# One more second-round expert through ScalarE and GpSimd, and the transposes of the first maxima behind a late product

## The chip, the cores and the metric

The kernel runs on one core of one Trainium2 chip. The metric is device time in microseconds (us) of that core, median over runs; lower is better.

Engines are named as in the profile: PE is TensorE's matrix multiply and PEld its weight load, DVE is VectorE, ACT is ScalarE, POOL is GpSimd, SP issues the DMAs.

## What is computed

The input x is [8, 512, 128]. Two layers follow each other; each computes `x = x + s * silu(g)`, where s is a kind of attention and g a mixture of experts, both over the layer-normed x. The change touches the first layer's expert part alone, and the order of one step of its attention:

```python
for _ in range(2):                       # the two rounds (LOOPS)
    zn = rmsnorm(z, norm_w)
    combine = combine_weights(zn)        # router, [tokens, 8]
    h = silu(einsum('td,efd->tef', zn, w1))   # 8 experts, hidden size 256
    y = einsum('tef,edf->ted', h, w2)
    z = z + einsum('ted,te->td', y, combine)
```

The attention of the same layer has 16 heads of size 8 and a softmax over 512 keys. The second layer (a cumulative phase memory, an MLP and eight experts of its own) is not changed; its work for one batch element is spread over the first layer's work of the next one.

## The kernel before

The outer loop runs over 8 batch elements `b`, 512 tokens each, held as 4 tiles of 128. In each, every engine walks through 35 points `q`: 16 chunks `c` of the first round (q 0 to 15), three points between the rounds (q 16 to 18), 16 chunks of the second round (q 19 to 34). A chunk is one [128 x 512] piece of the hidden layer: PE makes it with three matmuls (L419, L420, L423), ACT applies silu (L909, `hid`), and after every odd chunk from the third on PE makes one expert's output y from two pieces (`expert`, 16 matmuls, L624). After the last chunk the eighth expert's y follows, behind the first scores of the softmax.

Who adds an expert's y to z is set by `ACT_EXPERTS`, 6 in both rounds. For experts 0 to 5, ACT scales y by the router's weight into `part_y` (`weighted`, four instructions at L893) and POOL adds that to z (`accumulate`, L988). For experts 6 and 7, DVE does scaling and addition at once, straight from PSUM, in four instructions each (`shares`, L1428). `shares` waits for all of POOL's additions (`za_ok`) first. When z is complete (`z_ok`), PE may use the two banks of `ps_u` for the softmax's value products (`values`, L733), POOL copies z for the gate (L1063), and DVE takes the second maxima apart (`negated_maxima(1)`, L1412 to L1415), which PE transposes into `mpt` (`shift_rows`, L384) right after the first value product.

All u, y, and some small results of PE take turns in the two banks of `ps_u` in the order of the list `x_order`; `bank_free` waits for whoever reads the result two places earlier in that list.

The softmax needs maxima first: 32 units of scores (`unit`, L640) lie among the points (`UNIT_AT`), DVE reduces each (`max_of`, L1403). After 16 units `negated_maxima(0)` (at q 19, DVE) makes `mp`, PE transposes it at chunk `MPT_C` = 2 of the second round (q 21, `shift_rows(0)`), ACT copies it to `mpt` before the next silu (L907), and SP sends it out and back.

The second layer's steps of the element before are placed at points by hand tables, one for each engine (`PE_AT`, `ACT_AT`, `DVE_AT`, `POOL_AT`) and run by `late`. At q 21 PE has one, the product of expert 5 of the second layer (L514, the "late product"); `late` comes after the point's units. The statistics of the next element are made at q 34 (`NEXT_AT`): on DVE `next_stats`, on POOL `next_scale` (L945, L946), which stands in POOL's queue at that point.

After the points comes the softmax proper: 16 steps v, each with two pairs of scores (L656), two exponentials on ACT (L925), and eight value matmuls (L733), with the next element's first steps between them. The wait of PE in front of the first value product is this:

```python
if g >= 2:
    e.wait_ge(w.o_ok, of.o_ok + g - 1)
else:
    e.wait_ge(w.z_ok, of.z_ok + (E0 - ACT_EXPERTS) * NT * LOOPS)
```

## Time and profile before

| what | value |
|---|---|
| median of 3 runs | 1208.18 us (1205.13 to 1209.09) |
| the profiled execution's own time | 1202.3 us |
| its span in the trace | 1200.2 us |
| granted TensorE clock, mean | 0.988 |
| PE busy | 1098.3 us, 92% |
| DVE busy | 862.7 us, 72% |
| ACT busy | 774.1 us, 65% |
| POOL busy | 413.9 us, 34% |

The span is the traced part of the profiled execution; the 2.1 us around it belong to its own time. "Busy" is the time in which an engine has an instruction under way. In rows of the timeline the first number is the start in us from the start of the span, the second the length; "x16" says that 16 instructions were merged in the row; the square bracket tells how long the engine stood idle before it, and who ended that.

### The profile page before, as it was taken

Reading aid. Unit: us, or ns where it says so; the run is one execution under the profiler, and the core shown is the slowest. Engines: PE = TensorE matmul, PEld = TensorE weight load, DVE = VectorE, ACT = ScalarE, POOL = GpSimd, SP = SyncE. Lnnn points to the kernel's source line nnn. Section 1 sums busy time; section 2 is a strip of 40 time slices with the busy share of each in tenths; the row PEclk is TensorE's granted clock in tenths of the full one; section 3 lists DMA queues with packets and bytes.
Section 4 is the critical chain, followed back from the end, with each engine's and each line's share of the span. In section 5 each row is a group of like instructions: output and inputs, shape, how many; then the busy total and the mean of one; then the engine's idle time right before and its main releaser. Section 6 shows DMA issues by size and latency. Waiting matters only on the chain.

```text
span 1200.2 us, 19100 instructions
## 1 busy us (share of the span) xinstructions
PE 1098.3 (92%) x7002; PEld 713.2 (59%) x7002; DVE 862.7 (72%) x1903; ACT 774.1 (65%) x1450; POOL 413.9 (34%) x347
## 2 busy tenths in 40 slices
PE   5889999999999999999999999999999999999867
PEld 4654466744767357762767536674476835776246
DVE  8776589665996579864886758966599657985165
ACT  3537776576755866568664777657675586756945
POOL 4212153520543234521535115352064422452043
PEclk9989999999999999999999999999999999999979
DMA  5100200002000110001100020000200011000000
GB/s 213 41 2 2 82 10 3 1 25 68 10 2 1 53 48 1 2 11 61 31 1 3 11 81 10 3 1 25 68 10 3 1 47 46 1 2 11 2 1 9
DMA packets 21572, 30.10 MB, mean 25 GB/s; under 512 B 2628, under 2 KB 17349, under 8 KB 21221
## 3 DMA queue, kind: packets, MB, share of 16 engines
q1 hardware_dynamic: 21480, 28.89, 7.5%
q8 instruction: 56, 0.92, 0.3%
q14 instruction: 36, 0.29, 0.1%
HBM read 20.07 MB, written 8.81 MB: 24 GB/s over the span
## 4 chain that ended last, share of the span: by engine, by line
PE 62%; ACT 19%; DVE 13%; issue 3%; POOL 2%; ACTq 0%; POOLq 0%; DVEq 0%
PE ps_u L624 16%; ACT probs L925 8%; PE ps_u L733 6%; PE ps_u L419 5%; PE ps_s L640 4%; PE ps_s L656 4%; PE ps_u L423 3%; PE ps_u L420 3%; DVE smax L1403 3%; PE ps_m L384 3%; ACT part_y L893 2%; PE ps_m L560 2%; PE ps_y L560 2%; DVE z L1428 2%; DVE inv L1346 2%
## 5 line engine op out<-in xcount | busy, mean ns | idle before, releaser
L1403 DVE TENSOR_REDUCE smax<-ps_s 128x2 f32<-128x1024 f32 x256 | 305.5, 1218 | 52.1 <-PE ps_s L640 49.5
L925 ACT ACTIVATE probs<-ps_s 128x1024 f32<-128x1024 f32 x256 | 245.5, 1025 | 42.5 <-PE ps_s L656 42.0
L624 PEld LDWEIGHTS ps_u<-w_sb,hid 128*128 128x128 f32 x2048 | 243.6, 192 | 32.7 <-ACT hid L909 22.7
L624 PE MATMUL ps_u<-w_sb,hid 128*128 128x128 f32 x2048 | 252.5, 277 | 7.0 <-ACT hid L909 6.3
L909 ACT ACTIVATE hid<-ps_u 128x512 f32<-128x512 f32 x256 | 152.0, 600 | 113.6 <-PE ps_u L423 111.1
L988 POOL TENSOR_TENSOR z<-z,part_y 128x512 f32<-128x512 f32 x96 | 128.8, 1342 | 205.3 <-ACT part_y L893 204.3
L893 ACT ACTIVATE part_y<-ps_u,cw 128x128 f32<-128x128 f32 x384 | 109.8, 371 | 92.7 <-PE ps_u L624 76.4
L733 PE MATMUL ps_u<-probs,v_aug 128*32 128x512 f32 x1024 | 136.4, 604 | 13.2 <-ACT probs L925 7.1
L419 PE MATMUL ps_u<-x_hi,w_hi 128*128 128x512 f32 x256 | 128.3, 501 | 8.3 <-ACT hid L909 4.1
L420 PE MATMUL ps_u<-x_hi,w_lo 128*128 128x512 f32 x256 | 102.0, 399 | 0.0
L423 PE MATMUL ps_u<-x_lo,w_hi 128*128 128x512 f32 x256 | 101.9, 398 | 0.1
L656 PE MATMUL ps_s<-q_st,k_st 64*128 64x512 bf16 x512 | 88.2, 384 | 13.3 <-ACT probs L925 10.9
L640 PE MATMUL ps_s<-k_st,q_st 64*128 64x512 bf16 x512 | 90.8, 389 | 4.3 <-DVE smax L1403 3.9
L419 PEld LDWEIGHTS ps_u<-x_hi,w_hi 128*128 128x128 f32 x256 | 48.6, 190 | 50.1 <-issue 29.4
L656 PEld LDWEIGHTS ps_s<-q_st,k_st 64*128 64x128 bf16 x512 | 20.1, 93 | 90.0 <-ACT probs L925 82.2
L945 POOL TENSOR_SCALAR rstd_d<-mv 128x4 f32<-128x4 f32 x8 | 1.6, 194 | 208.5 <-DVE mv L1098 208.5
L1035 POOL TENSOR_TENSOR mix<-mix,o_sb 128x512 f32<-128x512 f32 x24 | 31.1, 1297 | 75.2 <-ACT o_sb L862 75.2
L423 PEld LDWEIGHTS ps_u<-x_lo,w_hi 128*128 128x128 f32 x256 | 48.4, 189 | 14.3 <-DVE x_lo L1145 3.1
L1277 DVE RECIPROCAL oden<-ps_m 128x16 f32<-128x16 f32 x32 | 8.3, 258 | 65.3 <-PE ps_m L384 65.3
L733 PEld LDWEIGHTS ps_u<-probs,v_aug 128*32 128x32 f32 x1024 | 20.4, 107 | 58.3 <-issue 44.0
L640 PEld LDWEIGHTS ps_s<-k_st,q_st 64*128 64x128 bf16 x512 | 20.1, 93 | 56.5 <-issue 29.6
L420 PEld LDWEIGHTS ps_u<-x_hi,w_lo 128*128 128x128 f32 x256 | 49.1, 192 | 5.4 <-issue 3.4
(292 smaller groups left out, 1863.7 us busy)
## 6 DMA issues: line engine op xcount, KB each, us to landing
scr_q<-work SPq DMA_DIRECT2D x8, 384.0 KB, 3.4
scr_k<-work SPq DMA_DIRECT2D x8, 384.0 KB, 2.5
q_st<-scr_q SPq DMA_DIRECT2D x32, 96.0 KB
k_st<-scr_k SPq DMA_DIRECT2D x32, 96.0 KB
x_next<-in_x SPq DMA_DIRECT2D x8, 256.0 KB, 2.8
q_st<-scr_q SPq DMA_DIRECT2D x32, 64.0 KB
k_st<-scr_k SPq DMA_DIRECT2D x32, 64.0 KB
out<-outb SPq DMA_DIRECT2D x8, 256.0 KB, 2.7
```

Source lines behind the costliest of these rows:

```text
L419: e.matmul(u, hi[:, cols], m_hi[:, :], start=True, stop=False)
L420: e.matmul(u, lo[:, cols], m_hi[:, :], start=False, stop=False)
L423: e.matmul(u, hi[:, cols], m_lo[:, :], start=False, stop=True).then_inc(done, 1)
L624: i = e.matmul(bank[:, t * P:(t + 1) * P], hid[:, m % RING, t * P:(t + 1) * P], w2_sb[:, m, :], start=c == 0, stop=c == 1)
L640: i = e.matmul(ps_s[:, 2 * (n % 2) + half, :], q_st[rows_, j, t * P:(t + 1) * P], k_st[rows_, j, :], start=True, stop=True)
L656: i = e.matmul(ps_s[:, 2 * pair + a, :], k_st[rows_, j, kt * P:(kt + 1) * P], q_st[rows_, j, :], start=True, stop=True)
L733: i = e.matmul(ps_u[32 * a:32 * a + 32, g % 2, :], v_aug[:, kt * H + HJ * half + j, :], probs[:, v % 2, a, :], start=kt == 0, stop=kt == N ...
L893: i = a(part_y[:, n % 2, t, :], bank[:, t * P:(t + 1) * P], ACT.Copy, scale=cw[:, t, ex:ex + 1])
L909: a(hid[:, c % RING, :], x_of("u", loop, c), ACT.Silu).then_inc(w.h_ok, 1)
L925: a(probs[:, v % 2, 2 * pair:2 * pair + 2, :], ps_s[:, 2 * pair:2 * pair + 2, :], ACT.Exp, scale=float(HD) ** -0.5).then_inc(w.p_ok, 1)
L988: e.tensor_tensor(z[:, :, :], z[:, :, :], part_y[:, n % 2], ALU.add).then_inc(w.za_ok, 1)
L1403: e.tensor_reduce(smax[:, t, first:first + 3:2], ps_s[:, bank:bank + 2, :], AX.X, ALU.max).then_inc(w.max_ok, 1)
```

## The change

`ACT_EXPERTS` becomes a pair, 6 for the first round and 7 for the second. In the second round expert 6 now goes through `weighted` on ACT (at q 34, behind the last silu) and through `accumulate` on POOL (behind the loop over the points), and `shares(1)` on DVE keeps expert 7 alone. The counts that waits compare with follow from that. The transposes of the first maxima move on PE from before the units and the late steps of q 21 to behind them.

```diff
@@ -231,7 +231,8 @@
 
 
 
-        ACT_EXPERTS = 6
+        ACT_EXPERTS = (6, 7)
+        DVE_EXPERTS = LOOPS * E0 - sum(ACT_EXPERTS)
         ACT_SHARES = 6
         ROUND_HEADS = (8, 8)
         ROUND_HEAD0 = (0, 8)
@@ -241,9 +242,9 @@
         A_BATCH = dict(
             nstats_ok=1, nrstd_ok=2, nz_ok=1, nssq_ok=1, nzs_ok=1, nzT_ps=1, nT_ok=1, qkv_ps=3, part_ok=2, rest_ok=2,
             parts_ok=2, v_ok=1, scr_out=32, early_stack=16 * STACK_DMAS, late_stack=16 * STACK_DMAS, x_used=1, ssq_ok=1, rstd_ok=1, zs_ok=NT,
-            z_ok=(E0 - ACT_EXPERTS) * NT * LOOPS, zT_ps=LOOPS, xT_ok=LOOPS, hi_ok=LOOPS, lo_ok=LOOPS, lg_ps=LOOPS,
+            z_ok=DVE_EXPERTS * NT, zT_ps=LOOPS, xT_ok=LOOPS, hi_ok=LOOPS, lo_ok=LOOPS, lg_ps=LOOPS,
             lg_ok=LOOPS, lt_in=LOOPS, lt_ok=LOOPS, cw_ok=LOOPS, u_ps=LOOPS * C0, h_ok=LOOPS * C0, y_ps=LOOPS * E0,
-            yc_ok=ACT_EXPERTS * LOOPS, za_ok=ACT_EXPERTS * LOOPS, zc_ok=1, s1_ps=UNITS, max_ok=UNITS, mp_ok=2, mpt_ps=2,
+            yc_ok=sum(ACT_EXPERTS), za_ok=sum(ACT_EXPERTS), zc_ok=1, s1_ps=UNITS, max_ok=UNITS, mp_ok=2, mpt_ps=2,
             mpt_ok=2, m_out=32, early_shift=64, late_shift=64, s2_ps=8 * NT, p_ok=8 * NT, pv_ps=4 * NT, o_ok=4, oN_ps=4,
             on_ok=4, onT_ps=1, hT_ok=1, att_ps=1, gate_ok=1, x1_ok=1, stats_ok=1, rs2_ok=2, yn_ok=NT, ynb_ok=1, ynT_ps=1,
             yT_ok=1, hi2_ok=1, lo2_ok=1, lg1_ps=1, mq_ps=2, r_ok=E1, a_ok=E1, abs_ok=1, tg_ok=1, ph_ok=2, sc_ok=2,
@@ -590,10 +591,10 @@
                     kind, loop, m = x_order[n - 2]
                     if kind == "u":
                         e.wait_ge(w.h_ok, of.h_ok + C0 * loop + m + 1)
-                    elif kind == "y" and m < ACT_EXPERTS:
-                        e.wait_ge(w.yc_ok, of.yc_ok + ACT_EXPERTS * loop + m + 1)
+                    elif kind == "y" and m < ACT_EXPERTS[loop]:
+                        e.wait_ge(w.yc_ok, of.yc_ok + ACT_EXPERTS[0] * loop + m + 1)
                     elif kind == "y":
-                        e.wait_ge(w.z_ok, of.z_ok + NT * ((E0 - ACT_EXPERTS) * loop + m - ACT_EXPERTS + 1))
+                        e.wait_ge(w.z_ok, of.z_ok + NT * ((E0 - ACT_EXPERTS[0]) * loop + m - ACT_EXPERTS[loop] + 1))
                     elif kind == "zT":
                         e.wait_ge(w.xT_ok, of.xT_ok + 2)
                     elif kind == "lg":
@@ -695,9 +696,6 @@
                                 scores(0, 0)
                                 scores(0, 1)
                             expert(loop, E0 - 1)
-                        if loop and c == MPT_C:
-                            bank_free("mpt", 1, 0)
-                            shift_rows(0, x_of("mpt", 1, 0))
                     elif q == C0 + 1:
                         bank_free("zT", 1, 0)
                         for c in range(WARM if b else 0):
@@ -720,6 +718,9 @@
                             unit(n)
                     if b:
                         late(b - 1, q, PE_AT)
+                    if loop and c == MPT_C:
+                        bank_free("mpt", 1, 0)
+                        shift_rows(0, x_of("mpt", 1, 0))
 
                 def values(v):
                     g, kt = v // NT, v % NT
@@ -728,7 +729,7 @@
                         if g >= 2:
                             e.wait_ge(w.o_ok, of.o_ok + g - 1)
                         else:
-                            e.wait_ge(w.z_ok, of.z_ok + (E0 - ACT_EXPERTS) * NT * LOOPS)
+                            e.wait_ge(w.z_ok, of.z_ok + DVE_EXPERTS * NT)
                     for a, (half, j) in enumerate(heads(g)):
                         i = e.matmul(ps_u[32 * a:32 * a + 32, g % 2, :], v_aug[:, kt * H + HJ * half + j, :],
                                      probs[:, v % 2, a, :], start=kt == 0, stop=kt == NT - 1,
@@ -883,7 +884,7 @@
 
                 def weighted(loop, ex):
 
-                    n = ACT_EXPERTS * loop + ex
+                    n = ACT_EXPERTS[0] * loop + ex
                     e.wait_ge(w.y_ps, of.y_ps + E0 * loop + ex + 1)
                     e.wait_ge(w.cw_ok, of.cw_ok + loop + 1)
                     if b or n >= 2:
@@ -907,7 +908,7 @@
                             e.copy(mpt[0:n, :], x_of("mpt", 1, 0).bitcast(BF16)[0:n, 0:S]).then_inc(w.mpt_ok, 1)
                         e.wait_ge(w.u_ps, of.u_ps + C0 * loop + c + 1)
                         a(hid[:, c % RING, :], x_of("u", loop, c), ACT.Silu).then_inc(w.h_ok, 1)
-                        if c % 2 and 3 <= c < 2 * ACT_EXPERTS + 3:
+                        if c % 2 and 3 <= c < 2 * ACT_EXPERTS[loop] + 3:
                             weighted(loop, (c - 3) // 2)
                     elif q == C0 + 2:
                         e.wait_ge(w.zT_ps, of.zT_ps + 2)
@@ -979,7 +980,7 @@
                 d = per_batch[b - 1] if b else None
 
                 def accumulate(loop, ex):
-                    n = ACT_EXPERTS * loop + ex
+                    n = ACT_EXPERTS[0] * loop + ex
                     e.wait_ge(w.yc_ok, of.yc_ok + n + 1)
                     if n:
                         e.wait_ge(w.za_ok, of.za_ok + n)
@@ -1052,14 +1053,15 @@
                         if q == C0:
                             e.wait_ge(w.ssq_ok, of.ssq_ok + 1)
                             power(rstd[:, :], ssq[:, :], 1.0 / D, 1e-6, w.rstd_ok)
-                        if c is not None and c % 2 == 0 and 4 <= c < 2 * ACT_EXPERTS + 4:
+                        if c is not None and c % 2 == 0 and 4 <= c < 2 * ACT_EXPERTS[0] + 4:
                             accumulate(loop, (c - 4) // 2)
                         if q == NEXT_AT and b + 1 < B:
                             next_scale(per_batch[b + 1])
                     if b:
                         late(q)
                 if now:
-                    e.wait_ge(w.z_ok, of.z_ok + (E0 - ACT_EXPERTS) * NT * LOOPS)
+                    accumulate(1, ACT_EXPERTS[1] - 1)
+                    e.wait_ge(w.z_ok, of.z_ok + DVE_EXPERTS * NT)
                     e.tensor_copy(gate[:, :, :], z[:, :, :]).then_inc(w.zc_ok, 1)
                 if b + 1 < B:
                     nx = per_batch[b + 1]
@@ -1417,13 +1419,13 @@
 
                 def shares(loop):
 
-                    e.wait_ge(w.za_ok, of.za_ok + ACT_EXPERTS * (loop + 1))
-                    for ex in range(ACT_EXPERTS, E0):
-                        n = (E0 - ACT_EXPERTS) * loop + ex - ACT_EXPERTS
+                    e.wait_ge(w.za_ok, of.za_ok + sum(ACT_EXPERTS[:loop + 1]))
+                    for ex in range(ACT_EXPERTS[loop], E0):
+                        n = (E0 - ACT_EXPERTS[0]) * loop + ex - ACT_EXPERTS[loop]
                         e.wait_ge(w.y_ps, of.y_ps + E0 * loop + ex + 1)
                         bank = x_of("y", loop, ex)
                         for t in range(NT):
-                            if ex > ACT_EXPERTS:
+                            if ex > ACT_EXPERTS[loop]:
                                 e.wait_ge(w.z_ok, of.z_ok + NT * n - NT + t + 1)
                             stt(z[:, t, :], bank[:, t * P:(t + 1) * P], cw[:, t, ex:ex + 1], z[:, t, :],
                                 ALU.mult, ALU.add).then_inc(w.z_ok, 1)
@@ -1441,7 +1443,7 @@
                                       ).then_inc(w.v_ok, 1)
                     if q == C0:
                         shares(0)
-                        e.wait_ge(w.z_ok, of.z_ok + (E0 - ACT_EXPERTS) * NT)
+                        e.wait_ge(w.z_ok, of.z_ok + (E0 - ACT_EXPERTS[0]) * NT)
                         sum_squares(w.ssq_ok)
                     if q == C0 + 1:
                         e.wait_ge(w.rstd_ok, of.rstd_ok + 1)
```

## Rows read from the trace of the kernel before

**Rows 1.** The page, busy time of each engine over the whole span

```profile
PE 1098.3 (92%) x7002; PEld 713.2 (59%) x7002; DVE 862.7 (72%) x1903; ACT 774.1 (65%) x1450; POOL 413.9 (34%) x347
```

**Rows 2.** Who waited for whom: total us, times, longest us

```profile
PE ps_u L384 <- DVE mp L1415: 10.0, 8, 1.3
...
PE ps_u L733 <- DVE z L1428: 6.2, 8, 0.8
```

**Rows 3.** Busy time by window: us, PE, PEld, DVE, ACT, POOL, PEclk, DMA share, GB/s

```profile
196.00:221.00 25.00, 23.61 (x158) 17.88 (x155) 23.75 (x53) 15.09 (x41) 13.46 (x10) 1.00 0.01 3
```

**Rows 4.** Timeline, PE around the first maxima's transposes, second batch element

```profile
202.49 0.39 PE L423 MATMUL ps_u<-x_lo,w_hi 128*128 128x512 f32 x1
204.14 0.38 PE L384 MATMUL ps_u<-ident_b,mp 128*24 128x128 bf16 x4 [1.26 <-DVE mp L1415]
204.46 1.16 PE L514 MATMUL ps_m<-v_sb,fr 128*128 128x128 f32 x8
205.37 0.48 PE L419 MATMUL ps_u<-x_hi,w_hi 128*128 128x512 f32 x1
...
211.46 2.05 PE L624 MATMUL ps_u<-w_sb,hid 128*128 128x128 f32 x16
```

**Rows 5.** Timeline, ACT and DVE in the same stretch

```profile
201.12 0.63 ACT L853 ACTIVATE fr<-fr 128x512 f32<-128x512 f32 x1
...
208.74 1.15 ACT L893 ACTIVATE part_y<-ps_u,cw 128x128 f32<-128x128 f32 x4 [1.79 <-DVE cw L1215]
...
209.76 1.16 ACT L862 ACTIVATE o_sb<-ps_m,cw 128x128 f32<-128x128 f32 x4
...
210.76 1.30 ACT L909 ACTIVATE hid<-ps_u 128x512 f32<-128x512 f32 x2
```

**Rows 6.** Timeline, PE around the transposes of the first batch element

```profile
74.50 0.38 PE L384 MATMUL ps_u<-ident_b,mp 128*24 128x128 bf16 x4 [1.18 <-DVE mp L1415]
74.82 0.39 PE L640 MATMUL ps_s<-k_st,q_st 64*128 64x512 bf16 x2
75.14 0.51 PE L419 MATMUL ps_u<-x_hi,w_hi 128*128 128x512 f32 x1
```

**Rows 7.** Timeline, PE from the seventh expert on, second batch element

```profile
244.85 1.95 PE L624 MATMUL ps_u<-w_sb,hid 128*128 128x128 f32 x16
...
247.27 2.05 PE L624 MATMUL ps_u<-w_sb,hid 128*128 128x128 f32 x16
...
250.63 1.07 PE L733 MATMUL ps_u<-probs,v_aug 128*32 128x512 f32 x8 [0.77 <-DVE z L1428]
251.80 0.38 PE L384 MATMUL ps_m<-ident_b,mp 128*24 128x128 bf16 x4
```

**Rows 8.** Timeline, ACT in the same stretch

```profile
245.67 1.28 ACT L925 ACT_TABLE_LOAD   x1
...
252.60 5.75 ACT L925 ACTIVATE probs<-ps_s 128x1024 f32<-128x1024 f32 x6 [0.98 <-PE ps_s L656]
```

**Rows 9.** Timeline, DVE and POOL in the same stretch

```profile
248.12 1.02 POOL L946 TENSOR_TENSOR rstd_n<-rstd_n,minus_half 128x4 f32<-128x4 f32 x1
...
249.36 1.13 DVE L1428 SCALAR_TENSOR_TENSOR z<-ps_u,cw,z 128x128 f32<-128x128 f32 x4 [0.60 <-PE ps_u L624]
...
250.55 0.61 POOL L1063 COPY gate<-z 128x512 f32<-128x512 f32 x1 [1.41 <-DVE z L1428]
```

**Rows 10.** Timeline, POOL: an addition, and the last batch element's end

```profile
242.36 1.27 POOL L988 TENSOR_TENSOR z<-z,part_y 128x512 f32<-128x512 f32 x1 [3.09 <-ACT part_y L893]
...
1107.17 0.61 POOL L1063 COPY gate<-z 128x512 f32<-128x512 f32 x1 [6.91 <-DVE z L1428]
```

**Rows 11.** Timeline, ACT: scaled copies, then a table switch to the square root

```profile
161.37 1.15 ACT L893 ACTIVATE part_y<-ps_u,cw 128x128 f32<-128x128 f32 x4 [1.19 <-PE ps_u L624]
162.53 1.28 ACT L847 ACT_TABLE_LOAD   x1
163.82 0.73 ACT L847 ACTIVATE acc<-acc,tiny 128x512 f32<-128x512 f32 x1
```

## Prediction, written before the changed kernel was run

> **What bounds the kernel now.** I read the page first: PE is busy for 92% of the span, DVE for 72%, ACT and POOL for less [rows 1]. Busy PE time hides waits at single places, so the list of waits came next, for the two places that the change touches. PE stands idle for 10.0 us in all until DVE's `mp`, once for each of the 8 batch elements, and 6.2 us, again 8 times, until the last addition to z [rows 2]. The change aims at the first with the moved transposes and at the second with the seventh expert. Everything else follows from what ends last at these two places, which the timeline shows. The elements repeat to a few hundredths of a microsecond, so I work in the second and say where the first and the last differ.
>
> **Edit 1, the transposes behind the late product.** Nothing is removed or added: PE's 4 transposes and 8 matmuls of the late product change places, ACT's copy to `mpt` and SP's transfers keep theirs. Before, chunk 2 issues its last matmul at 202.49, then PE waits until 204.14, transposes, and issues the product from 204.46 to 205.37, 0.91 us [rows 4]. The product needs the squared piece that ACT had long made: the last square of the eight ends at 201.12 + 0.63 = 201.75 [rows 5]. So in the new order the product fills the wait, and the transposes still start at 204.14, since `mp` comes from DVE no earlier. Chunk 3 starts at 204.46 instead of 205.37: a gap of 1.26 us gives back 0.91.
>
> Does that reach the end? Expert 0's output would be ready 0.9 us earlier, but ACT's scaled copies of it start at 208.74 because they wait for DVE's `cw`, the router's weights [rows 5]. In that stretch DVE is busy for 23.75 of 25 us [rows 3]; it makes `mp`, one maximum and then the router's weights back to back, and none of these waits for the piece of PE's work that becomes earlier. Behind the copies stand ACT's copies for the second layer (209.76) and only then silu 4 (210.76) [rows 5]. Silu 4 frees the bank that expert 1's product takes, and PE starts that at 211.46, right behind it (210.76 + 0.60, the first of two) [rows 4, 5]. So PE would run 0.9 us ahead from 204.5, meet chunk 5's bank (held until 208.74 + 1.15 = 209.89) and be back in its old place at 211.46. I take **0** for the seven elements that have a late product; the bounds are 0 and 7 x 0.91 = -6.4 us.
>
> The first element has no late product, but one unit of scores goes ahead of the transposes. Its issue takes 75.14 - 74.82 = 0.32 us and now fills part of a 1.18 us wait [rows 6]. There ACT has no copies of the second layer in between, so I take **-0.3 us**, bounds 0 and -0.3.
>
> **Edit 2, expert 6 on ACT and POOL.** Removed: four DVE instructions, 1.1 us (a set like the one at 249.36, 1.13 us [rows 9]). Before, they hid behind PE's last expert, since DVE then waits 0.60 us for it [rows 9], so their removal saves nothing by itself. Added: four copies on ACT, 1.15 us [rows 11], and one addition on POOL, 1.27 us [rows 10]. No DMA is involved, and the bank of expert 6 is freed by ACT instead of DVE with nobody near who needs it before the value products.
>
> *The way through z.* Expert 6's output ends at 244.85 + 1.95 = 246.80 [rows 7]. ACT copies at 246.84 to 247.99; the lag of 0.04 is that from PE's 247.27 + 2.05 = 249.32 to DVE's 249.36 [rows 7, 9]. POOL could add from 248.0, but the new addition stands behind the loop over the points, and so behind `next_scale`, whose power ends at 248.12 + 1.02 = 249.14 [rows 9]. The addition takes 249.15 to 250.42. `shares(1)` waits for it, so expert 7's four instructions start at about 250.46 instead of 249.36, which is 1.10 us later, and z is complete at 251.59 instead of 250.49. Queued behind that wait on DVE are the second maxima and the next element's normalisation; on POOL, the gate's copy; on PE, the first value product (250.63), the transposes (251.80) and then the third pair of scores, for which ACT's third pair of exponentials at 252.60 has been waiting 0.98 us [rows 7, 8]. All of it moves by **1.10 us**.
>
> *The way through ACT.* The copies stand between the last silu and the exponentials. The table load for the exponential ran from 245.67 to 246.95 behind the silu, hidden by expert 6's product [rows 8]. A table load after such copies comes behind them, right in front of the function that needs it, and that function starts 0.01 us after it: 161.37 + 1.15 = 162.52, load at 162.53, square root at 163.82 [rows 11]. So the load loses its cover: 248.00 to 249.28, and the first exponential starts at 249.29. Six exponentials took 5.75 us, 0.96 each [rows 8], so the fourth ends at 253.13, 0.53 us after the old start of the fifth. The first value product now also waits for the second exponential, which ends at 251.21, and for the pair of scores behind it (0.3 us): 251.57 against 250.63, or 0.94 us late. The page "ScalarE: Activation LUTs" of the Trainium skill, section "What ACT_TABLE_LOAD costs", puts a drain of about 1.38 us behind each load; rows 11 show 0.01 us there. By it this way would give the third pair a start 1.9 us late and would be the longer one.
>
> The two ways run side by side, so a whole element costs the larger, 1.10 us. That holds for the second to the seventh element. In the last one POOL has no power in that place (it had stood idle 6.91 us before the gate's copy [rows 10]), so the addition is ready in time and the way through ACT is left: 0.94. In the first element no second-layer output stands on DVE ahead of the statistics, so POOL's power comes earlier against expert 6, and I take the way through ACT there too: 0.94. None of it is made up later: in the softmax the exponentials, the products between them and DVE's chain for the next element all start from this point, and all by 0.9 to 1.1 us later. DVE is no bound here, so relieving it brings nothing. The Trainium skill, page "Perfetto Trace Analysis", section "Optimizing Scalar/DVE Operations", speaks for such a shift only where DVE is saturated; in rows 3 it is, in the stretch of the moved expert it waits [rows 9].
>
> **Sum.** 6 x 1.10 + 2 x 0.94 = 8.5 us, less 0.3: **+8.2 us**. Against the profiled execution's own time, 1202.3 us, that is 1210.5. The median of the three runs lies 5.9 us above that execution; a shift of fixed waits moves both alike, so I say 1208.2 + 8.2 = **1216.4 us** for the median, 0.7% slower.
>
> **Rivals.**
> - *The early work of PE stays.* If expert 1's product doesn't hold PE back at 211.46, all seven gains of 0.91 arrive: 1208.2 + 8.2 - 6.4 = 1210.0 us. For it: PE is the busiest engine [rows 1]. Against it: ACT's wait for `cw` [rows 5]. Chance 0.13.
> - *Faster: the tail is covered and the gaps are closed.* The place is ACT's 0.98 us in front of the third pair [rows 8]. If the softmax is paced by PE's other products, a late start of its first exponentials falls into such idle time and costs nothing; it decides once POOL's addition ends before 249.32, when expert 7's output is there anyway. Then 1208.2 - 6.4 - 0.3 gives 1201.5 us. Against it: POOL is in `next_scale` until 249.14 [rows 9]. Chance 0.06.
> - *The table switch costs more than its load.* With the drain that the Trainium skill names above, the way through ACT would decide. As a mechanism of this kernel: the exponentials would wait as long again as a load after it, 1.28 us more than the 0.53 us by which the third pair is late, so 8 x 1.8 - 0.3 = +14.1, 1222.3 us. The square root's start speaks against it [rows 11]. Chance 0.03.
>
> **Numbers.** The forecast has a chance of 0.73. Between it and the first rival lies a part of the gain, 1212 to 1213 us, 0.05. A measurement of this kernel can tell about 0.3%, 3.6 us, from no change. The forecast, its half-way case and the last rival lie above 1211.8: slower 0.81. The first rival is within: 0.13. Faster 0.06. The range takes the forecast with the spread of the runs shown (4 us) and reaches down to the first rival: 1210.0 to 1220.0.
>
> **What would show it.** Right: the first exponential of each element starts about 2.1 us later against expert 6, with the table load behind four copies; expert 7's additions on DVE start behind POOL's addition, which starts as the power ends; PE's wait before the first value product grows from 0.77 to about 1.7; the product L514 stands in front of the transposes, whose wait shrinks to about 0.4, while expert 1's product still starts right behind silu 4. Wrong: a distance from the transposes to the seventh expert that is 0.9 us shorter than 244.85 - 204.14 = 40.71 us, or third exponentials that start less than 0.9 us later against it.

## The result, and the profile after

| what | before | after |
|---|---|---|
| median of 5 runs | 1208.18 us (1205.13 to 1209.09) | 1214.99 us (1214.53 to 1216.46) |
| ratio of the times, 95% interval | | 1.0058 (1.0038 to 1.0077) |
| the profiled execution's own time, its span | 1202.3, 1200.2 us | 1215.09, 1213.3 us |
| granted TensorE clock, mean | 0.988 | 0.981 |

The changed kernel is slower: 6.8 us by the medians, 4.6 to 9.3 us by the interval. The forecast was +8.2 us (1216.4), its range 1210 to 1220.

The page of the kernel after gives the busy times and two of the groups that grew.

```profile
PE 1106.9 (91%) x7002; PEld 720.3 (59%) x7002; DVE 854.3 (70%) x1871; ACT 780.9 (64%) x1482; POOL 423.9 (35%) x355
...
L989 POOL TENSOR_TENSOR z<-z,part_y 128x512 f32<-128x512 f32 x104 | 138.7, 1334 | 211.8 <-ACT part_y L894 210.8
L894 ACT ACTIVATE part_y<-ps_u,cw 128x128 f32<-128x128 f32 x416 | 118.9, 370 | 110.9 <-PE ps_u L625 88.3
```

The shift of work itself is as written: DVE has 32 instructions fewer than in [rows 1], ACT 32 more, POOL 8 more, and DVE's busy share falls from 72% to 70%. That the time rises all the same can't be read from shares, only from the places where something waits.

**The first place, the transposes.** The list of waits of the kernel after, PE's part; lines after the edit stand one or two lower than before.

```profile
PE ps_u L385 <- DVE mp L1417: 3.0, 8, 0.5
```

Against [rows 2] 7.0 of the 10.0 us are gone. The timeline of the kernel after, PE in the second element, shows what came of them.

```profile
205.08 0.39 PE L424 MATMUL ps_u<-x_lo,w_hi 128*128 128x512 f32 x1
205.31 1.05 PE L515 MATMUL ps_m<-v_sb,fr 128*128 128x128 f32 x8
206.74 0.38 PE L385 MATMUL ps_u<-ident_b,mp 128*24 128x128 bf16 x4 [0.37 <-DVE mp L1417]
207.05 0.50 PE L420 MATMUL ps_u<-x_hi,w_hi 128*128 128x512 f32 x1
...
212.45 0.39 PE L641 MATMUL ps_s<-k_st,q_st 64*128 64x512 bf16 x2 [0.51 <-DVE smax L1405]
...
214.06 2.05 PE L625 MATMUL ps_u<-w_sb,hid 128*128 128x128 f32 x16 [0.33 <-ACT hid L910]
```

The product stands in front of the transposes, and chunk 3 follows them at once. Yet expert 1's product starts 214.06 - 206.74 = 7.32 us after the transposes, and before it was 211.46 - 204.14 = 7.32 [rows 4]. PE now waits for a maximum of DVE and then for silu 4, which is where the 0.9 us went.

**The second place, the seventh expert.** Timeline of the kernel after, PE; expert 6's output is complete at 247.46 + 1.95 = 249.41.

```profile
247.46 1.95 PE L625 MATMUL ps_u<-w_sb,hid 128*128 128x128 f32 x16
...
249.87 2.05 PE L625 MATMUL ps_u<-w_sb,hid 128*128 128x128 f32 x16
252.98 0.39 PE L657 MATMUL ps_s<-q_st,k_st 64*128 64x512 bf16 x2 [1.05 <-ACT probs L926]
253.89 0.39 PE L657 MATMUL ps_s<-q_st,k_st 64*128 64x512 bf16 x2 [0.52 <-ACT probs L926]
254.29 1.07 PE L734 MATMUL ps_u<-probs,v_aug 128*32 128x512 f32 x8
255.45 0.38 PE L385 MATMUL ps_m<-ident_b,mp 128*24 128x128 bf16 x4
```

The same stretch of the kernel after on ACT.

```profile
249.44 1.14 ACT L894 ACTIVATE part_y<-ps_u,cw 128x128 f32<-128x128 f32 x4 [1.19 <-PE ps_u L625]
250.60 1.28 ACT L926 ACT_TABLE_LOAD   x1
251.90 3.77 ACT L926 ACTIVATE probs<-ps_s 128x1024 f32<-128x1024 f32 x4
256.25 3.77 ACT L926 ACTIVATE probs<-ps_s 128x1024 f32<-128x1024 f32 x4 [0.59 <-PE ps_s L657]
```

And on POOL and DVE.

```profile
250.72 1.02 POOL L947 TENSOR_TENSOR rstd_n<-rstd_n,minus_half 128x4 f32<-128x4 f32 x1
251.71 1.27 POOL L989 TENSOR_TENSOR z<-z,part_y 128x512 f32<-128x512 f32 x1
...
253.01 1.13 DVE L1430 SCALAR_TENSOR_TENSOR z<-ps_u,cw,z 128x128 f32<-128x128 f32 x4 [2.66 <-POOL z L989]
```

The copies are done at 250.58, but POOL is in the power until 251.7, adds until 252.98, and DVE, which had stood idle 2.66 us, begins expert 7 at 253.01. On ACT the load stands behind the copies, in front of the exponentials, and no wait of ACT hides it. Counted from expert 6's end, the first value product comes at 4.88 us (before 250.63 - 246.80 = 3.83 [rows 7]) and the transposes of the second maxima at 6.04 (before 5.00).

**How it repeats.** The start of the second maxima's transposes is a clean mark in every element. Of the distances between neighbouring marks the shortest full one is 142.69 us before and 143.76 after, and most lie within 0.05 of it (two are 0.2 to 0.3 longer in every kernel). That is **+1.07 us** an element. From the first to the eighth mark it is 999.50 and 1006.78 us, 7.28 more: the first six distances grew by 1.00 to 1.09 us each, 6.31 together, and the last by 0.97. This is the change in the second to the eighth element, and the table below compares kernels by the same marks.

**The rest of the difference of the spans.** The spans differ by 13.1 us: 7.3 between these marks, 2.6 ahead of the first and 3.2 behind the last. The first element's own share (0.69 us at its end, see below) lies in the 2.6. Busy time by window (columns as in [rows 3]) shows these ends. The kernel before:

```profile
70.00:110.00 40.00, 37.72 (x235) 25.86 (x237) 29.25 (x72) 21.98 (x47) 9.51 (x9) 0.96 0.01 2
...
1170.00:1201.00 31.00, 21.61 (x139) 19.05 (x137) 16.87 (x27) 15.84 (x32) 10.97 (x9) 0.92 0.03 9
```

The kernel after:

```profile
70.00:112.00 42.00, 39.67 (x230) 27.59 (x229) 27.73 (x66) 22.64 (x50) 10.75 (x10) 0.89 0.01 2
112.00:1118.00 1006.00, 944.05 (x6086) 612.41 (x6085) 730.95 (x1609) 672.50 (x1282) 369.63 (x306) 1.00 0.07 22
...
1180.00:1214.00 34.00, 26.06 (x142) 23.43 (x140) 16.72 (x27) 15.68 (x32) 10.81 (x9) 0.80 0.03 8
```

For the thousand microseconds in the middle the granted clock is 1.00, the level of 2.4 GHz; at the two ends it is a mix with the lower level, and another mix in each execution. The profiled execution of before had more of the high level there than most. The e4 run below, in effect the kernel before once more, shows it:

```profile
70.00:112.00 42.00, 39.93 (x226) 28.66 (x230) 29.04 (x68) 21.98 (x49) 9.28 (x9) 0.87 0.01 2
...
1176.00:1206.00 30.00, 21.64 (x132) 19.45 (x131) 15.43 (x26) 14.34 (x31) 10.34 (x8) 0.86 0.03 9
```

It reached its first mark at 112.87 us (108.92 before, 111.50 after) and took 999.35 us from there to the eighth.

### The profile page after: what moved, and what is told of

Read it like the earlier page. It is cut to its first block, busy times and chain, and to the rows that moved or that the text cites. A ratio compares the mean times of both kernels' runs of the same rounds, so it can differ in the third digit from the quotient of the medians.

```text
span 1213.3 us, 19116 instructions
## 1 busy us (share of the span) xinstructions
PE 1106.9 (91%) x7002; PEld 720.3 (59%) x7002; DVE 854.3 (70%) x1871; ACT 780.9 (64%) x1482; POOL 423.9 (35%) x355
## 4 chain that ended last, share of the span: by engine, by line
PE 58%; ACT 23%; DVE 14%; issue 3%; POOL 2%; DMA 0%; ACTq 0%; POOLq 0%; DVEq 0%
PE ps_u L625 14%; ACT probs L926 9%; PE ps_u L734 6%; PE ps_u L420 4%; PE ps_s L641 4%; ACT part_y L894 4%; PE ps_s L657 4%; DVE smax L1405 3%; PE ps_u L424 3%; PE ps_u L421 3%; PE ps_m L385 2%; PE ps_m L561 2%; PE ps_y L561 2%; ACT hid L910 2%; DVE inv L1348 2%
## 5 line engine op out<-in xcount | busy, mean ns | idle before, releaser
L989 POOL TENSOR_TENSOR z<-z,part_y 128x512 f32<-128x512 f32 x104 | 138.7, 1334 | 211.8 <-ACT part_y L894 210.8
L894 ACT ACTIVATE part_y<-ps_u,cw 128x128 f32<-128x128 f32 x416 | 118.9, 370 | 110.9 <-PE ps_u L625 88.3
```

The lines of the kernel that those rows point to most:

```text
L894: i = a(part_y[:, n % 2, t, :], bank[:, t * P:(t + 1) * P], ACT.Copy, scale=cw[:, t, ex:ex + 1])
L989: e.tensor_tensor(z[:, :, :], z[:, :, :], part_y[:, n % 2], ALU.add).then_inc(w.za_ok, 1)
```

## The experiments

Three groups, each on one chip with the kernel before run beside it, 5 rounds each. "Mark to mark" is the shortest of the six distances between the marks of the first seven elements, which leaves out those that a short dip of the clock made longer: one each in the profiled executions of e5 and e6, two each in those of x1 and x3, by 1.1 to 1.7 us.

| run | median, us | ratio, 95% interval | mark to mark, us |
|---|---|---|---|
| before | 1207.6 to 1208.3 in the three groups | | 142.69 |
| the change | 1214.99 | 1.0058 (1.0038 to 1.0077) | 143.76 |
| e1 transposes alone | 1207.95 | 1.0002 (0.999 to 1.0015) | 142.69 |
| e2 expert alone | 1214.69 | 1.0051 (1.0036 to 1.0066) | 143.73 |
| e3 addition ahead of the power | 1211.63 | 1.0027 (1.0015 to 1.004) | 143.40 |
| e4 (nothing issued) | 1208.51 | 0.9996 (0.9979 to 1.0014) | 142.69 |
| e5 four copies, unread | 1216.15 | 1.0065 (1.0043 to 1.0087) | 143.53 |
| e6 one addition, unread | 1216.52 | 1.0074 (1.0061 to 1.0087) | 143.59 |
| x1 transposes behind the router | 1208.36 | 1.0014 (0.9998 to 1.003) | 143.06 |
| x3 the same, second maxima earlier | 1209.96 | 1.0017 (1.0004 to 1.003) | 142.72 |
| x4 second maxima earlier, split | 1203.34 | 0.995 (0.9937 to 0.9964) | 142.17 |
| x5 x4 and another bank | 1198.77 | 0.9921 (0.9908 to 0.9934) | 141.72 |
| x6 the bank alone | 1207.4 | 0.9988 (0.9979 to 0.9997) | 142.64 |

**e1_transposes_only.** The kernel before, with only this:

```diff
-                        if loop and c == MPT_C:
-                            bank_free("mpt", 1, 0)
-                            shift_rows(0, x_of("mpt", 1, 0))
...
                         late(b - 1, q, PE_AT)
+                    if loop and c == MPT_C:
+                        bank_free("mpt", 1, 0)
+                        shift_rows(0, x_of("mpt", 1, 0))
```

> The kernel before with the first maxima's transposes moved behind the late product, and nothing else. My theory: PE runs 0.9 us ahead after them and is back in its old place at expert 1's product, which waits for silu 4, so the distance from the first to the second transposes of an element stays 47.65 us and the time is the kernel before's less 0 to 0.5 us. If the gain stays, each of seven elements is 0.9 us shorter, the distance is about 46.7 us, and the time falls by 6.4 us.

Measured: no difference, and mark to mark to the hundredth what it was. Its timeline, PE in the second element:

```profile
208.23 0.38 PE L384 MATMUL ps_u<-ident_b,mp 128*24 128x128 bf16 x4 [0.36 <-DVE mp L1415]
...
215.56 0.71 PE L624 MATMUL ps_u<-w_sb,hid 128*128 128x128 f32 x4 [0.33 <-ACT hid L909]
```

Again 7.3 us (215.56 - 208.23) from the transposes to expert 1. The gap of 1.26 us closes to 0.36, and nothing of it arrives. The rival "the early work of PE stays" falls.

**e2_expert_only.** The whole diff of the change without the part quoted for e1.

> The changed kernel with the transposes in their old place: the seventh expert alone. My theory: it carries the whole loss, so about 1.07 us more for each middle element (distance 48.7 us), and a time within 1 us of the changed kernel's. If the move of the transposes gives something, this one is slower than the changed kernel, by up to 6.4 us.

Measured: the whole loss. The expert carries it, and the two edits don't act on each other.

**e3_add_before_power.** The whole change, with POOL's addition of expert 6 moved ahead of `next_scale`:

```diff
                             accumulate(loop, (c - 4) // 2)
+                        if q == NEXT_AT:
+                            accumulate(1, ACT_EXPERTS[1] - 1)
                         if q == NEXT_AT and b + 1 < B:
                             next_scale(per_batch[b + 1])
...
-                    accumulate(1, ACT_EXPERTS[1] - 1)
```

> The changed kernel with POOL's seventh addition ahead of the power for the next element's statistics. If the longer of two ways counts, z is complete about 1.1 us earlier, but the exponentials still start late by copies and table load, so a middle element gets shorter by only 0.1 to 0.6 us (distance 48.2 to 48.6 us) and the time falls by 1 to 4 us. If POOL's queue is the one cause, the distance returns to 47.65 us and the time to the kernel before's.

Measured: mark to mark 143.40, so 0.36 of the 1.07 us go when the addition leaves its place in POOL's queue, and 0.71 stay. The timeline of e3, with expert 6's output complete at 250.76, POOL:

```profile
252.02 1.27 POOL L989 TENSOR_TENSOR z<-z,part_y 128x512 f32<-128x512 f32 x1 [4.43 <-ACT part_y L894]
253.37 0.19 POOL L946 TENSOR_SCALAR rstd_n<-mv_n 128x4 f32<-128x4 f32 x1
```

PE:

```profile
255.25 0.39 PE L657 MATMUL ps_s<-q_st,k_st 64*128 64x512 bf16 x2 [0.52 <-ACT probs L926]
255.56 1.06 PE L734 MATMUL ps_u<-probs,v_aug 128*32 128x512 f32 x8
256.45 0.39 PE L385 MATMUL ps_m<-ident_b,mp 128*24 128x128 bf16 x4
```

This is ACT's way by itself: PE waits for exponentials, not for z. The value product comes 4.80 us after expert 6's end, 0.97 later than before, as I had worked out (0.94). But the transposes follow it after 0.89 us, where it was 1.17 [rows 7]: before, they had been waiting for `mp`, which DVE makes behind expert 7's additions, and that wait now lies under the late product. So 0.28 us come back at once.

**e4_copies_unread.** Meant to put four copies whose results nobody reads behind the last silu of the kernel before; no addition, nothing else. I put it in a branch that stands between the two rounds, where its condition is never true:

```diff
+                        if loop and c == C0 - 1:
+                            e.wait_ge(w.y_ps, of.y_ps + E0 + ACT_EXPERTS + 1)
+                            e.wait_ge(w.za_ok, of.za_ok + 2 * ACT_EXPERTS - 1)
+                            for t in range(NT):
+                                a(part_y[:, 0, t, :], x_of("y", 1, ACT_EXPERTS)[:, t * P:(t + 1) * P], ACT.Copy,
+                                  scale=cw[:, t, ACT_EXPERTS:ACT_EXPERTS + 1])
```

> The kernel before, with DVE adding experts 6 and 7 as it did, and ACT making four scaled copies of expert 6 that nobody reads, behind the last silu. z's way is the old one, ACT's is the changed kernel's. My theory: 0.6 to 0.95 us more for each element, 5 to 7.5 us in all, and a first exponential 2.1 us later. If ACT's copies are covered by its idle time in front of the third pair of exponentials, the time stays the kernel before's.

Measured: nothing, because nothing was issued. A miss as an experiment; as a second sight of the kernel before it served above.

**e5_copies_unread_again.** The same copies behind the last silu, this time in the branch of the chunks and read from `hid` in SBUF:

```diff
+                                a(part_y[:, 0, t, :], hid[:, (C0 - 3) % RING, t * P:(t + 1) * P], ACT.Copy,
```

> The kernel before, with four further scaled copies on ACT behind the last silu of each element, from SBUF into a buffer that nobody reads, released by expert 6's product; DVE still adds experts 6 and 7. ACT's way alone is lengthened. After e3 (a middle element 0.70 us longer) I expect the same here: 0.7 us for each element, 5 to 6 us in all, with the table load behind the copies. If ACT's idle time covers the copies, the time and the period of 142.7 us stay.

Measured: +0.84 us mark to mark. Its timeline, ACT:

```profile
247.66 1.28 ACT L916 ACTIVATE part_y<-hid,cw 128x128 f32<-128x128 f32 x4 [1.19 <-PE ps_u L624]
248.94 1.28 ACT L931 ACT_TABLE_LOAD   x1
250.24 3.77 ACT L931 ACTIVATE probs<-ps_s 128x1024 f32<-128x1024 f32 x4
```

From SBUF the four took 1.28 us, 0.14 more than from PSUM in the kernel after. Take that off, and 0.70 are left, as in e3 (0.71). So ACT's way costs this with all additions left on DVE and POOL's queue untouched: the copies with the load behind them are the cause, and neither `z` nor the removed DVE work has a part in it. No run separates the copies from the load. An estimate from the rows of the kernel after: with the load out of the way, four exponentials of 3.77 us from 1.19 us after expert 6's end would be through at 4.96, and the third pair started only at 5.80 before; the second would end at 3.13, and the value product follows it by 0.45 (253.84 to 254.29), at 3.58 against 3.83 before. So the copies alone would cost nothing. The median gives more than the marks here: 8.6 us against 7 x 0.84 = 5.9; what makes up the rest stays open, as in e6 below.

**e6_addition_unread.** The kernel before, with an addition of constants behind POOL's power, for which DVE waits ahead of expert 7:

```diff
+                    e.wait_ge(w.y_ps, of.y_ps + 2 * E0 - 1)
+                    e.tensor_tensor(idle[:, :], ones_row[:, :], ones_row[:, :], ALU.add).then_inc(w.za_ok, 1)
...
+                        if loop and ex == E0 - 1:
+                            e.wait_ge(w.za_ok, of.za_ok + ACT_EXPERTS * LOOPS + 1)
```

> The kernel before, with one further addition on POOL behind the loop over the points (two constant tiles into one that nobody reads), which expert 7's additions on DVE wait for; ACT keeps its old work. z's way alone is lengthened. Expected: z complete 1.1 us later in the middle elements, period 142.7 + 1.07 = 143.8 us, 7 us in all. If ACT's way was the real cause of the loss, the period stays near 142.7 us.

Measured: +0.90 us in the middle elements and nothing in the last, where POOL has no power: its distance from first to second transposes is 47.65 us, as before. Its timeline, POOL, DVE and PE:

```profile
253.27 1.04 POOL L1064 TENSOR_TENSOR idle<-ones_row 128x512 f32<-128x512 f32 x1
```

```profile
254.40 1.12 DVE L1433 SCALAR_TENSOR_TENSOR z<-ps_u,cw,z 128x128 f32<-128x128 f32 x4 [1.47 <-PE ps_u L625]
```

```profile
255.66 1.06 PE L734 MATMUL ps_u<-probs,v_aug 128*32 128x512 f32 x8 [1.65 <-DVE z L1433]
```

POOL's addition ends at 254.31 and DVE starts at 254.40; the profile names PE as releaser, though PE had been done at 253.48. This addition was 0.23 us shorter than the change's (1.04 against 1.27); with that back it is 1.1 us, the way through z alone, with the load covered. The times give more than the marks: 1.0074 is 8.9 us, and six times 0.90 is 5.4, with one element of the profiled execution 1.6 us longer on top. What makes up the rest stays open, so this run shows the way through z by the marks of one execution and not by its median.

**x1_maxima_after_router.** If the first gap is worth nothing because ACT waits for `cw`, then DVE should make `cw` first, and `mp` behind it; PE's transposes go to chunk 4.

```diff
-        V_AT, MPT_C, NEG_AT, NEXT_AT, EARLY = (1, 2, 19, 34, ())
+        V_AT, MPT_C, NEG_AT, NEXT_AT, EARLY = (1, 4, 20, 34, ())
```

> Experts as before, transposes behind the late steps, and DVE's splitting of the first maxima behind the router's weights (point 20 instead of 19), with their transposes at chunk 4 instead of 2. If PE is held in this stage by DVE's weights, these come 0.85 us earlier and with them expert 1's product, and no gap is left before the transposes: a middle element is 0.6 to 0.9 us shorter, period about 142.0 us, 4 to 6 us in all. If something else holds it, nothing changes.

Measured: 0.37 us more mark to mark. Its timeline, PE and DVE:

```profile
210.07 0.39 PE L640 MATMUL ps_s<-k_st,q_st 64*128 64x512 bf16 x2 [1.52 <-DVE smax L1403]
```

```profile
208.80 1.22 DVE L1403 TENSOR_REDUCE smax<-ps_s 128x2 f32<-128x1024 f32 x1
209.93 0.68 DVE L1353 TENSOR_TENSOR probs<-mem,probs 128x512 f32<-128x512 f32 x1
210.53 1.77 DVE L1354 TENSOR_TENSOR acc<-mem,probs 128x512 f32<-128x512 f32 x1
```

```profile
210.46 1.30 POOL L1035 TENSOR_TENSOR mix<-mix,o_sb 128x512 f32<-128x512 f32 x1 [4.38 <-ACT o_sb L862]
```

ACT did get `cw` 0.7 us earlier (its copies start at 208.21 here, with the first mark at 109.13), and PE then waited 1.52 us for a maximum instead. DVE makes all three, `cw`, `mp` and the maxima, back to back, so their order picks who waits. But the order isn't all that this run changed: DVE's work itself became longer. The product at 210.53 took 1.77 us; in the kernel before, on DVE, it took this:

```profile
210.31 0.69 DVE L1354 TENSOR_TENSOR acc<-mem,probs 128x512 f32<-128x512 f32 x1
```

There POOL stood idle until 211.00, and here ACT's earlier work let POOL's addition begin at 210.46, ahead of the product. L1357 went from 0.68 to 1.74 us in the same way and L1358 from 1.77 to 0.68, so DVE has about 1.05 us more in this stretch (the 1.77 us of the first product stand in all eight elements). That is more than the 0.37 us lost. So neither order that was tried, on PE alone (e1) or on both (x1), helps; whether an order of DVE's queue without this collision would, no run shows.

**x3_both.** x1, and `negated_maxima(1)` on DVE ahead of `shares(1)`, with the transposes on PE ahead of the value products.

```diff
-                    values(v)
                     if v == 0:
...
                         shift_rows(1, ps_m[:, :])
+                    values(v)
...
-                shares(1)
                 negated_maxima(1)
+                shares(1)
```

> As x1, and DVE splits the second maxima ahead of the last two experts' additions, while PE transposes them ahead of the first value product, in the 0.77 us that it waits for z. The transposes' 0.3 us leave the way to the third pair of scores, the additions start up to 0.3 us later: 0 to 0.3 us less than x1 for each element, period 141.7 to 142.0 us, 5 to 8 us below the kernel before.

Measured: 142.72, by the marks nothing (the ratio of the times, 1.0017, is a little above 1, and its profiled execution has two dips of the clock). The third exponentials start 5.41 us after expert 6's end instead of 5.80, so the tail gained 0.39, and the x1 part (0.37) gave it back.

**x4_second_maxima_early.** The gain of x3 without x1's loss: the second maxima are negated and split at point 32, where DVE has 0.59 us idle, and PE's order is that of x3.

```diff
+                    if q == (32 if b else 33):
+                        negated_maxima(1)
...
                 shares(1)
-                negated_maxima(1)
```

> Experts and first transposes as in the kernel before. DVE splits the second maxima at point 32 (33 in the first element), where it waited 0.59 us, and PE transposes them ahead of the first value product. If z's last addition and the transposes behind it set the restart of the softmax, the third pair of exponentials comes 0.3 to 0.5 us earlier in each element: period 142.2 to 142.4 us, 2.4 to 4 us in all. If ACT or PE sets it, nothing changes.

Measured: -0.52 us mark to mark and a ratio of 0.995. Its timeline, PE:

```profile
252.53 0.61 PE L656 MATMUL ps_s<-q_st,k_st 64*128 64x512 bf16 x4
253.06 0.39 PE L384 MATMUL ps_m<-ident_b,mp 128*24 128x128 bf16 x4
253.90 1.06 PE L733 MATMUL ps_u<-probs,v_aug 128*32 128x512 f32 x8 [0.45 <-DVE z L1428]
```

The transposes lie in the old wait for z, and 0.45 us of this wait are left. The splitting itself is shorter too. In the kernel before one of its four steps on DVE was this:

```profile
250.61 0.60 DVE L1413 SCALAR_TENSOR_TENSOR mrest<-smax,mp 128x32 f32<-128x32 f32 x1
```

It ran beside POOL's copy of z for the gate (250.55, 0.61 us [rows 9]), in all eight elements. In x4 the same step at 247.35 has POOL idle and takes 0.19. So 0.41 us of the way from z to the second transposes was this copy, and moving the copy behind the splitting might be a cure by itself; no run tries it.

**x5_value_bank_free.** The wait for z is one for a bank: the first value product writes the bank from which DVE still adds expert 7. An empty turn in the order of the banks turns their parity, so that the product meets expert 6's bank. Its wait is then shorter by expert 7's four additions, and the transposes go back behind the product.

```diff
-            x_order += [("zT", loop, 0)] if loop else []
+            x_order += [("gap", loop, 0), ("zT", loop, 0)] if loop else []
...
-                            e.wait_ge(w.z_ok, of.z_ok + (E0 - ACT_EXPERTS) * NT * LOOPS)
+                            e.wait_ge(w.z_ok, of.z_ok + (E0 - ACT_EXPERTS) * NT * LOOPS - (0 if g else NT))
```

> As before, with the second maxima split at point 32 and one empty turn in the order of the two u/y banks between the rounds, so that the first value product goes into the seventh expert's bank, which DVE leaves 1.7 us before z is complete. PE then waits for nothing before the first value product: 0.77 us less, and 0.2 us less for the maxima: period 141.7 to 141.9 us, 6.5 to 8 us in all, where ACT's exponentials become the bound. If the empty turn costs PE a wait between the rounds, that is given back.

Measured: 1198.77 us, ratio 0.9921, mark to mark -0.97 us. Its timeline, PE:

```profile
249.15 2.05 PE L626 MATMUL ps_u<-w_sb,hid 128*128 128x128 f32 x16
251.13 0.60 PE L658 MATMUL ps_s<-q_st,k_st 64*128 64x512 bf16 x4
251.67 1.07 PE L736 MATMUL ps_u<-probs,v_aug 128*32 128x512 f32 x8
252.55 0.39 PE L384 MATMUL ps_m<-ident_b,mp 128*24 128x128 bf16 x4
252.87 0.39 PE L658 MATMUL ps_s<-q_st,k_st 64*128 64x512 bf16 x2
```

PE goes from expert 7 through scores, product and transposes without a gap, and ACT runs its exponentials from 251.57 on back to back, so it is ACT that bounds this place now, as expected. The kernel beats both others: by 0.8% the one before, by some 16 us (1214.99 - 1198.77) the changed one. The marks account for 8 x 0.97 = 7.8 us, if the first element gains as the others do; the interval says 8.0 to 11.1. The small rest isn't assigned to anything.

**x6_bank_alone.** The bank turn of x5 with the second maxima left in their old place.

> The empty turn alone, with the second maxima where they were, behind z's last addition. The value product no longer waits, but the transposes behind it still wait for maxima that are ready at the old time, so the gain is at most the difference of the two ways: 0 to 0.1 us for each element, period 142.6 to 142.7 us. If the period falls as in x5, the maxima weren't the second wait.

Measured: 142.64, next to nothing. Its timeline, PE:

```profile
252.11 1.06 PE L736 MATMUL ps_u<-probs,v_aug 128*32 128x512 f32 x8
254.11 0.38 PE L384 MATMUL ps_m<-ident_b,mp 128*24 128x128 bf16 x4 [0.94 <-DVE mp L1418]
```

The product is early, and PE then waits 0.94 us for `mp`. Two waits lay on the same spot, one over the other; the bank alone gives 0.05 us, the maxima alone 0.52 (x4, which has PE's transposes ahead of the product too), both together 0.97.

## Why the prediction was right, and where it was off

- **Edit 1 is worth 0 in the seven elements.** Right, by e1 and by both distances of 7.32 us. The reason given holds but is not the whole one: PE runs ahead, and meets not only the bank but also DVE's maxima (0.51 us), before silu 4 lets expert 1 go. All of these hang on DVE's full queue [rows 3]; x1 agrees with that, but its longer products keep it from being a proof.
- **Edit 1 in the first element, -0.3 us.** Open. It takes 36.32 us from the first transposes to the second in e1 and 36.74 in e4, 36.75 in the kernel after and 37.10 in e2: 0.3 to 0.4 shorter with the move in both pairs. But the clock in this stretch differs from run to run by more than that (34.42 in the profiled before), so this agrees and proves nothing.
- **The way through z, 1.10 us in six elements.** Right: 1.07 in the change (1.00 to 1.09 by element), 1.1 from e6 with its shorter addition made good, which is an estimate. The addition starts as the power ends, as forecast, and e3 takes just this away.
- **The way through ACT, 0.94 us in two elements.** Mis-sized, by a quarter: 0.71 in e3, 0.70 in e5 with its longer copies taken off, and 0.69 in the first and the last element of the change themselves, where the third exponentials start 6.49 us after expert 6's end (105.82 to 112.31 and 1112.60 to 1119.09) instead of 5.80 (103.93 to 109.73 and 1103.43 to 1109.23). The delay of the value product was right (0.97). What failed is the step from there: I took the delay of the product for the delay of all behind it. Between the product and the third pair stand the transposes, and their start at 251.80 [rows 7] was set by `mp`, not by the product: freed of `mp`, they follow it 0.28 us sooner. (The last distance between marks grew by 0.97, not 0.69. The other 0.28 arise far from the edits: an exponential that starts 29.60 us after the seventh mark in the kernel before starts at 29.88. The same happens in e2, e3 and e5, which also have the four more instructions on ACT, and in none of the other kernels. Why stays open.)
- **The sum.** With what was measured, 6 x 1.07 + 2 x 0.69 - 0.3 = 7.5 us instead of 8.2, where no run confirms the 0.3; the runs say 6.8, within 4.6 to 9.3. That a shift of fixed waits moves median and profiled execution alike also held, once the profiled execution of before was seen as a favourable one.
- **The rivals.** "The early work of PE stays" fell with e1. "Faster" needed POOL's addition to end before 249.32 on the old scale. e3 gave it its early place (it ends 2.53 us after expert 6's output, 249.33 on the old scale) and was still slower, since the copies and the load cost 0.7 by themselves. "The table switch costs more than its load" fell in the kernel after: the load ends at 250.60 + 1.28 = 251.88, and the exponential starts at 251.90. The Trainium skill's page "ScalarE: Activation LUTs", section "What ACT_TABLE_LOAD costs", adds a drain of about 1.38 us to each load; these rows show 0.02.
- **The signs.** The first exponential came 2.49 us after expert 6's end instead of 0.36, so 2.1 later. The distance from the first transposes to the seventh expert is 247.46 - 206.74 = 40.72 us (40.71 before). The third exponentials came at 6.84 instead of 5.80, so 1.04 later. The wait of the transposes fell to 0.37. One sign had another shape than forecast: PE's wait before the value product is no longer one of 1.7 us but two waits for exponentials (1.05 and 0.52) ahead of scores. At this product the two ways end within 0.1 us of each other (4.88 us behind expert 6 here, 4.80 in e3). The third that e3 gives back lies behind it: the transposes follow after 1.16 us here, where `mp` is late with z, and after 0.89 in e3.

## What to carry to other kernels

Before work is shifted to an idle engine, look at what stands in that engine's queue at that very place, and what the engine's next instruction had hidden: here four VectorE instructions that had been hidden cost 1.07 us per element once they were moved. The way through GpSimd, behind a power, costs about that much alone, the way through ScalarE, with a table load laid bare, 0.71 alone, and both together cost the larger, not the sum; mending one would have left the other. A gap closed upstream is worth nothing if the next meeting point is paced by another engine, and a wait in the list may hide a second one under it (x6 and x4 against x5): undo them together, or the first one tried looks worthless. A new order can also make two engines meet that had not met (x1). Where a product waits for the last reader of a bank, ask whether another bank would already be free.

## What the runs showed of the hardware that was not expected

- **The clock at the ends.** Nearly all differences between executions of one kernel lie where the granted clock is below 1.00, ahead of the first softmax (0.96, 0.89 and 0.87 in three executions) and behind the last one (0.92, 0.80 and 0.86). Marks in a stretch at 1.00 resolve 0.02 us, where medians resolve 2 us. Short dips fall in the middle too, six in thirteen profiled executions: one element of e6 took 145.18 us instead of 143.59, and the granted clock from 830 to 837 us was 0.76 there.
- **Two-input products on VectorE beside GpSimd.** In x1 the product at 210.53 took 1.77 us where its neighbour took 0.68; a GpSimd addition ran from 210.46 to 211.76. The Trainium skill, page "SBUF — State Buffer", section "Who interferes with whom", says that a VectorE instruction with two SBUF inputs contends with a GpSimd instruction that reads SBUF. The trace agrees: the product is 1.09 us longer, and the two overlap for 1.23 us. The same product took 0.69 us in the first seven elements of the kernel before, with GpSimd idle. Not every overlap costs: L1357 of the kernel before started at 212.17, 0.05 us ahead of a GpSimd instruction, and took its usual 0.68.
- **Sources.** Four scaled copies took 1.28 us from SBUF (e5) and 1.14 from PSUM; the GpSimd addition took 1.04 us with one tile as both inputs (e6) and 1.27 with two.
